# Reordering the work within one turn of a loop that runs the attention of one sequence beside the MLP of the sequence before

### What does this kernel compute?

```python
def _features(x, omega, quad_nodes, quad_weights):
    xn = x / jnp.maximum(jnp.linalg.norm(x, axis=-1, keepdims=True), 1e-12)
    proj = jnp.einsum('bhtd,rhdm->rbhtm', xn, omega)
    ...
    arg = jnp.clip(proj * sqrt_2s - s, -20.0, 20.0)
    feat = jnp.exp(arg) / np.sqrt(M).astype(np.float32)
...
def step(carry, inp):          # one chunk of 128 tokens
    kv_prod = jnp.einsum('bhtf,bhtd->bhtfd', k_ch, v_ch)
    kv_cur = jnp.cumsum(kv_prod, axis=2) + kv_state[:, :, None]
    k_cur = jnp.cumsum(k_ch, axis=2) + k_state[:, :, None]
    ctx = jnp.einsum('bhtf,bhtfd->bhtd', q_ch, kv_cur)
    den = jnp.maximum(jnp.einsum('bhtf,bhtf->bht', q_ch, k_cur), 1e-06)
    ...
# attention: out @ Wout + bout.  MLP:
h = jnp.concatenate([x, -x], axis=-1)
h = s0 * _conn_dense(k0, h)
h = jax.nn.relu(h) * 2
h = s1 * _conn_dense(k1, h)
h = jax.nn.relu(h) * 2
h = s2 * _conn_dense(k2, h)
...
x = _layernorm(x + attention(x)); x = _layernorm(x + ffn(x))
```

### What does the change do?

The work stays the same, and its order in a turn changes on all engines. Layer two now stands wholly ahead of the chunks: tile 6 ahead of the first scores, tile 7 behind them. Layer three's token tiles stand between the chunks. The second half of the last chunk's causal sum comes last in a turn, behind `turn_in` of the next sequence, and the last output projection moves into the next turn, behind its first input projection, into the bank `s_ps`. The last residual and both layer norms' scales are then made at the start of the next turn on VectorE, the norms of token tiles 0 and 1 come behind the low part of the turned layer norm, `sq` has four tiles in place of two, and GpSimd's `finish` and `keep` come one turn later and in the other order.

```diff
 
 def use_proj(c):
-    return (46, 53, 54, 55)[c]
+    return (46, 53, 54)[c]
 
 
 
 GROUPS = ((0, 0), (0, 1), (1, 0), (1, 1))
 
 
-USES = 56
-TURNS = USES // RING
+USES = 55
+
+
+def turns(bank):
+
+    return (USES - bank + RING - 1) // RING
+
+
 F_RING = 2
...
             keep(0)
             mlp_weights()
-            with pool.Fori(0, B - 1) as i:
-                unit_vectors(i + 1, (i + 1) * P_STEPS)
-                keep(i + 1)
+            unit_vectors(1, P_STEPS)
+            keep(1)
+            with pool.Fori(0, B - 2) as i:
+                unit_vectors(i + 2, (i + 2) * P_STEPS)
                 finish(i)
+                keep(i + 2)
+            finish(B - 2)
 
...
             def square(t, a):
                 taken(use_qk(t), a)
-                act.wait_ge(sq_used, a * TT + max(t - 1, 0))
-                act.activation(sq[:, t % 2, :], qk[:, t, :], ACT.Square).then_inc(sq_ready, 1)
+                act.activation(sq[:, t, :], qk[:, t, :], ACT.Square).then_inc(sq_ready, 1)
 
...
             def sequence(f, a, following):
                 if a is not None:
-                    square(0, a)
-                    square(1, a)
+                    for t in range(3):
+                        square(t, a)
                 if f is not None:
                     for k in range(KT):
                         f_full(act, F_XT + k, f)
                         act.activation(xlnT[:, k, 0, :], fring[F_XT + k][:, :], ACT.Copy, scale=X_SCALE
                                        ).then_inc(f_high, 1)
                 if a is not None:
-                    square(2, a)
-                if f is not None:
-                    hidden_first(range(2), f)
-                if a is not None:
                     square(3, a)
                 if f is not None:
-                    hidden_first(range(2, HT), f)
+                    hidden_first(range(HT), f)
                     hidden(0, f)
...
                 if f is None:
                     act.wait_ge(om_ready, 1)
-                else:
-                    hidden(1, f)
                 for g, (half, w) in enumerate(GROUPS):
...
                                            bias=col(TOP), scale=col(NEG_SQRT2S)
                                            ).then_inc(ring_drained[n % RING], 1)
-                    if f is not None and g:
+                    if f is not None:
                         hidden(1 + g, f)
...
                                            ).then_inc(feat_exp, 1)
                 if f is not None:
-                    hidden(5, f)
+                    for m in range(5, HT):
+                        hidden(m, f)
                 for c in range(TT):
...
                                 state[part, :, hl, :], s_ps[part, 0:PAIRS * 2 * HD].rearrange(
                                     "p (g c) -> p g c", g=PAIRS), ACT.Copy).then_inc(s_copied, 1)
-                    if f is not None and c in (0, 2):
-                        hidden(6 + c // 2, f)
                 if following is not None:
...
                 tt(xres[:, c, :], ring[n % RING][:, 0:EMBED], xres[:, c, :], ALU.add
                    ).then_inc(ring_drained[n % RING], 1)
-                dve.wait_ge(ring_drained[n % RING], a * TURNS + (n // RING + 1))
+                dve.wait_ge(ring_drained[n % RING], a * turns(n % RING) + (n // RING + 1))
                 steps.mark(nc.vector.bn_stats(stats[:, 1, c, :], xres[:, c, :]))
+
+            def residual_last(f, steps):
+
+                dve.wait_ge(last_filled, f + 1)
+                tt(xres[:, TT - 1, :], s_ps[:, 0:EMBED], xres[:, TT - 1, :], ALU.add).then_inc(last_drained, 1)
+                dve.wait_ge(last_drained, f + 1)
+                steps.mark(nc.vector.bn_stats(stats[:, 1, TT - 1, :], xres[:, TT - 1, :]))
 
...
                 return rsqrt(steps, scale, var, scratch)
 
-            def sequence(f, a, more, base, total):
+            def sequence(f, a, base, total):
                 steps = Steps(dve, v_step, base, total)
-                beside = f is not None and a is not None and more
                 if a is not None:
                     qkv(0, a)
-                if f is not None and a is not None:
+                if f is not None:
+
+                    residual_last(f, steps)
+                    layernorm_scales(slice(0, 2), steps).then_inc(ln_scaled, 1)
+                if a is not None:
+                    qkv(1, a)
+                if f is not None:
                     dve.wait_ge(ln_scaled, f + 1)
                     for t in range(TT):
                         layernorm_out(t)
                 if a is not None:
-                    qkv(1, a)
+                    qkv(2, a)
+                if f is not None:
+                    for k in range(KT):
+                        low(k, f, fring[F_XT + k][:, :], xlnT[:, k, 0, :], xlnT[:, k, 1, :], f_drained[F_XT + k],
+                            False)
+                if a is not None:
                     norms(0, a)
                     norms(1, a)
                     guess_norms(0, range(0, 2), a, steps)
-                if f is not None:
-                    for k in range(KT):
-                        low(k, f, fring[F_XT + k][:, :], xlnT[:, k, 0, :], xlnT[:, k, 1, :], f_drained[F_XT + k],
-                            False)
-                if a is not None:
-                    qkv(2, a)
                     qkv(3, a)
+                if f is not None:
+                    hidden_first(range(4), f)
+                if a is not None:
                     norms(2, a)
-                if f is not None:
-                    hidden_first(range(2), f)
-                if a is not None:
                     norms(3, a)
                     guess_norms(1, range(2, 4), a, steps)
                 if f is not None:
-                    hidden_first(range(2, HT), f)
-                if f is not None:
+                    hidden_first(range(4, HT), f)
                     hidden(0, f)
-                    hidden(1, f)
                 for g, (half, w) in enumerate(GROUPS):
+                    if f is not None:
+                        hidden(1 + g, f)
                     if a is not None:
...
                     if f is None and g == 3:
                         mlp_gains()
-                    if f is not None:
-                        hidden(2 + g, f)
+                if f is not None:
+                    hidden(5, f)
+                    hidden(6, f)
                 if a is not None:
                     for half in range(2):
                         mask(0, half, a)
+                if f is not None:
+                    hidden(7, f)
+                    dve.wait_ge(stored, f * 16 + 16)
                 for c in range(TT):
                     if a is not None:
                         if c < TT - 1:
                             mask(c + 1, 0, a)
+                            take_sums(c, a, steps)
+                            divide(c, a, steps)
+                            mask(c + 1, 1, a)
+                            if c:
+                                residual(c - 1, a, steps)
+                    if f is not None:
+                        residual2(c, f, steps)
+                    if a is not None and c == TT - 1:
+                        residual(c - 1, a, steps)
                         take_sums(c, a, steps)
-                        if c < TT - 1 or not beside:
-                            divide(c, a, steps)
-                        if c < TT - 1:
-                            mask(c + 1, 1, a)
-                        if c:
-                            residual(c - 1, a, steps)
-                    if f is not None and c in (0, 2):
-                        hidden(6 + c // 2, f)
-                last = a is not None and not more
-                if last:
-                    residual(TT - 1, a, steps)
-                    steps.mark(layernorm_scales(slice(1, 2), steps))
-                    steps.sync()
-                if f is not None:
-                    dve.wait_ge(stored, f * 16 + 16)
-                    for t in range(TT):
-                        residual2(t, f, steps)
-                        if beside and t == 1:
-                            divide(TT - 1, a, steps)
-                        if last:
-                            layernorm_out(t)
-                if a is not None and more:
-                    residual(TT - 1, a, steps)
-                which = slice(int(f is None), 1 + int(more))
-                layernorm_scales(which, steps).then_inc(ln_scaled, 1)
+                        divide(c, a, steps)
                 if a is None:
+                    layernorm_scales(slice(0, 1), steps).then_inc(ln_scaled, 1)
                     dve.wait_ge(ln_scaled, f + 2)
...
                     ins.then_inc(ring_filled[USE_XT + k], 1)
 
-            def project_in(t, a):
-                for n, lo, hi in ((use_qk(t), 0, 2 * EMBED), (use_v(t), 2 * EMBED, 3 * EMBED)):
+            def project_in(t, a, parts=(0, 1)):
+                for part in parts:
```

(99 more changed lines are left out.)

5 lines of the change are left out of this document (2 added, 3 removed).

### Where does the old version spend its time?

The page is one execution under the profiler, slowest core; times in us unless marked ns, Lnnn a source line. Parts: engine busy times, 40 slices in busy tenths (PEclk is TensorE's granted clock), DMA queues, the critical chain, the costliest instruction groups (busy, mean ns, idle before and its releaser), DMA issues.

```text
span 1576.4 us, 33173 instructions
## 1 busy us (share of the span) xinstructions
PE 1456.9 (92%) x12928; PEld 895.3 (57%) x12928; DVE 945.8 (60%) x2124; ACT 671.4 (43%) x1156; POOL 301.1 (19%) x542
## 2 busy tenths in 40 slices
PE   5699999999999999999999999999999999999987
PEld 3464746557474564746557474564746556474554
DVE  3674656747466583656747466584666747466563
ACT  2526163361724526164361724527154361724521
POOL 4311030401304031040401304021040401304010
PEclk8699999999999999999999999999999999999999
DMA  3000000000000000000000000000000000000000
GB/s 115 1 2 14 3 27 2 16 13 15 14 2 28 1 15 14 2 27 2 15 15 15 14 2 28 1 15 14 2 27 2 15 15 15 14 2 14 1 15 14
DMA packets 21943, 22.54 MB, mean 14 GB/s; under 512 B 3112, under 2 KB 21416, under 8 KB 21800
## 3 DMA queue, kind: packets, MB, share of 16 engines
q1 hardware_dynamic: 21536, 20.26, 4.0%
q10 hardware_dynamic: 264, 0.00, 0.0%
HBM read 11.86 MB, written 8.39 MB: 13 GB/s over the span
## 4 chain that ended last, share of the span: by engine, by line
issue 73%; POOL 16%; PE 6%; ACT 1%; DVE 1%; POOLq 1%; DMA 0%; SPq 0%; DVEq 0%
POOL xn L363 3%; PE fring L880 3%; POOL xres L374 2%; POOL rn_t L356 2%; POOL rn L360 2%; POOL y L385 2%; POOL rn_t L358 2%; POOL rn_t L354 2%; POOL y L388 1%; PE ring L838 1%; POOLq L115 1%; ACT feat L475 1%; PE fring L892 1%; ACT feat L483 1%; POOL w L395 0%
## 5 line engine op out<-in xcount | busy, mean ns | idle before, releaser
L880 PE MATMUL fring<-h,w 128*128 128x512 f16 x2048 | 482.8, 388 | 1.4
L880 PEld LDWEIGHTS fring<-h,w 128*128 128x128 f16 x2048 | 196.3, 99 | 275.8 <-issue 40.3
L592 DVE SCALAR_TENSOR_TENSOR h<-fring,h 128x512 f16<-128x512 f32 x192 | 130.0, 689 | 294.9 <-ACT h L420 293.7
L636 DVE TENSOR_TENSOR probs<-ring,causal 128x512 f32<-128x512 f32 x256 | 161.5, 677 | 130.8 <-PE ring L931 130.8
L385 POOL TENSOR_TENSOR y<-y,mv 128x512 f32<-128x512 f32 x30 | 31.9, 1062 | 1062.7 <-DVE rs L535 1062.7
L420 ACT ACTIVATE h<-fring 128x512 f16<-128x512 f32 x192 | 117.6, 613 | 203.4 <-PE fring L880 184.5
L838 PE MATMUL ring<-wqkv_sb,xT 128*128 128x512 f32 (+1 forms) x512 | 175.3, 492 | 26.2 <-issue 24.2
L931 PE MATMUL ring<-feat 64*128 64x128 f32 x2048 | 167.2, 295 | 30.7 <-DVE feat L743 19.7
L475 ACT ACTIVATE feat<-ring,cst 128x512 f32<-128x512 f32 x256 | 179.2, 799 | 8.0 <-PE ring L916 8.0
L931 PEld LDWEIGHTS ring<-feat 64*128 64x128 f32 x2048 | 132.8, 191 | 62.7 <-issue 36.7
L483 ACT ACTIVATE feat<-feat,cst 128x512 f32<-128x512 f32 x256 | 165.7, 756 | 0.0
(11 more groups left out here) (114 smaller groups left out, 1751.3 us busy)
## 6 DMA issues: line engine op xcount, KB each, us to landing
x_land<-in_x SPq DMA_DIRECT2D x16, 512.0 KB, 4.8
out<-y SPq DMA_DIRECT2D x16, 512.0 KB, 2.9
h<-in_k SPq DMA_DIRECT2D x1, 1024.0 KB, 8.0
wqkv_sb<-in_Wqkv SPq DMA_DIRECT2D x1, 768.0 KB, 6.3
h<-in_k SPq DMA_DIRECT2D x1, 512.0 KB, 5.4
bqkv_sb<-in_bqkv SPq DMA_DIRECT2D x1, 384.0 KB, 6.9
om<-in_omega SPq DMA_DIRECT2D x16, 4.0 KB, 3.5
wout_sb<-in_Wout SPq DMA_DIRECT2D x1, 256.0 KB, 2.7
```

The lines of the kernel that those rows point to most:

```text
L592: stt(dst, bank, 0.0 if relu else X_SCALE, hi, ALU.max if relu else ALU.mult, ALU.subtract).then_inc(taken, 1)
L636: tt(probs[:, 2 * half + odd, :, :], ring[n % RING][:, :].rearrange("p (h t) -> p h t", h=4), causal[:, :].unsqueeze(1).to_broadcast([P, 4 ...
L880: ins = mm(fring[n % F_RING][:, :], w1[:, k, m * P:(m + 1) * P], h0[:, k, part, :], start=(k + part == 0), stop=(k == HT - 1 and part == 1))
```

### What were the times without the change?

| what | value |
|---|---|
| time, median of 3 | 1579.79 us (1578.1 to 1580.46) |
| profiled execution, its time | 1578.13 us |
| its span | 1576.4 us |
| mean granted clock of TensorE | 0.972 |
| TensorE busy | 1456.9 us (92%) |
| VectorE busy | 945.8 us (60%) |
| ScalarE busy | 671.4 us (43%) |
| GpSimd busy | 301.1 us (19%) |

### What was expected?

TensorE, busy 92% of the span, was taken as the bound. Terms of 3.5 + 0.4 + 0.8 - 0.4 = 4.3 us in 15 turns, plus 4 us once, took 1579.8 to 1649 us; predicted 1648, range 1612 to 1675.

### Faster or slower?

Run time went up by 7.0%.

The changed kernel takes 1689.64 us (median of 4 runs, 1685.81 to 1692.33) against 1579.65 us before: a ratio of 1.0696, 95% interval 1.0671 to 1.072. The time lies above the predicted range of 1612 to 1675 us. The mean granted clock of TensorE is 0.953 in the profiled run, 0.972 before.

What follows compares the result with a forecast made beforehand.

Steps and rivals of the forecast that it cites:

- The chain of unit vectors: GpSimd's two serial rounds making xn: last xn 16.0 us behind layer one's start instead of 12.4, a loss of 3.5 us a turn.
- The fourth square: ScalarE's fourth square waits for VectorE's late qkv(3) and delays layer one's draining: estimated loss of 0.4 us a turn.
- Layer one starts later: Only the v part of the last input projection still covers the turned layer norm: loss of some 0.8 us a turn.
- The scores and layer two's tile 6: Scores' wait for clamped features (about 2.4 us a turn) mostly becomes tile 6's wait for tile 4's bank: gain 0.4 us.
- The end of the run: Last residual and layer norm no longer covered by layer three: a loss of some 4 us, once.
- The strongest way to the other side: Freed layer norm outputs pull VectorE's norms ahead of layer one; only the scores' wait goes, 2.4 us a turn: 1545 us; faster 0.07.

### Why the prediction had the direction right and the size too small

**The measured outcome and its cause.** The kernel became 7.0% slower, 1579.65 to 1689.64 us; a turn of the loop grew by 7.5 us, from 94.7 to 102.2 us on the mean of 13. The main cause is the later place of the norms, guesses and squares on VectorE and ScalarE. It starts the chain that makes the unit vectors late, a chain that runs over VectorE and GpSimd and on which TensorE waits, and it delays the draining of layer one. With the norms, guesses and squares alone put back in their old order, the kernel took 1635.56 us, 54 of the 110 us less. The second cause is the jump back to the loop's head, now right behind 32 short matmuls: with only layer three's last 16 matmuls moved behind those, the kernel took 1657.42 us, 32 us less. Both made idle time, and behind idle time TensorE's clock fell to half more often: 25 times in 13 turns in place of 10. With both put right the kernel took 1613.21 us; 76 of the 110 us were then explained by two edits.

**The chain of unit vectors: right in kind, priced 0.9 us a turn too high.** The prediction said that the last xn would come 16.0 us behind layer one's start in place of 12.4, since the first guess would come behind the low part of the turned layer norm, and 13.9 us of serial work on GpSimd hang on it. The trace shows 15.8 us. The prediction put the cost at 3.9 us a turn with the square (3.5 + 0.4, where its own 16.0 - 12.4 is 3.6); the trace has layer one, layer two's start and the transposes waiting 0.8 + 1.6 + 2.0 = 4.4 us, where layer one and the transposes waited 0.9 + 0.5 = 1.4 us before, so 3.0 us. More than half of the new idle time stands at layer two's start, where TensorE waits for VectorE to drain tiles of layer one, which it now does behind the second guess. What the prediction did not say is that both halves must come early: with only the first guess put back, GpSimd stood idle 2.5 us for the second one, the wait for xn stayed at 2.0 us a turn and the kernel took 1657.38 us. The fourth square, to which it gave 0.4 us a turn, is small indeed: with it alone put later, the kernel took 1681.87 us, 8 us less.

**Layer one starts later: right.** 0.8 us a turn was forecast and the wait for the low part of xlnT, the turned layer norm, is 0.87 us, where there was none.

**The scores and layer two's tile 6: right in kind.** The prediction said that the scores' wait for the clamped features (1.3 us, 2.4 with the shorter gaps) would turn into a wait of 2 us of layer two's tile 6 for the bank of tile 4. The wait is 1.97 us. From the end of tile 5 to the end of the scores, tile 6's own 3.6 us left out, the time fell from 4.6 to 4.0 us: 0.6 us where 0.4 was forecast. With the scores put back in front the kernel took 1702.36 us, 13 us more, and its runs were 23 us apart; how much of it the clock took in each run stays open.

**The step that failed: the sum held only waits for other engines.** Two terms that the runs show were put at nothing, without a reason.
- The jump. The first input projection of a turn has a gap whose releaser the profile calls "issue". It was there before, 24.2 us in 26 gaps (1.9 us a turn in two parts), the largest row in the list of TensorE's waits, and the prediction passed over it. After, it is 42.4 us in 13 gaps, 3.3 us each. That it belongs to the jump is seen at the last turn of the changed kernel that has both halves: it stands behind the loop, has the same order, and has no gap at all. The rows are of TensorE's timeline, the end of the causal sum and the first input projection:

```profile
1525.56 0.40 PE L968 MATMUL o_ps<-feat,state 128*32 128x128 f32 x8
1525.89 2.85 PE L843 MATMUL ring<-wqkv_sb,xT 128*128 128x512 f32 x8
```

  The same 8 matmuls take 4.39 us behind a jump, in part at half clock. What hides part of the gap is the work in front of the jump. Before, this was 8 transposes and an output projection, 12 matmuls in 2.0 us. After, it was 32 matmuls in 1.1 us. With 16 matmuls of layer three behind those, 1.9 us of work more, the gap fell from 3.3 to 2.0 us. The Trainium skill ("Runtime: NRT & Kernel Launch", "Instruction fetch mechanics") says that a taken branch to a place outside what is held must fetch it before the engine can go on. The trace agrees. Inside the gap of the changed kernel 16 KB are moved while no input or output is under way (the last figure is GB/s, over 0.25 us), which is the size of one transfer of the page's DMA queue "instruction" (136 transfers, 2.23 MB):

```profile
606.50:607.25 0.75, 0.02 (x3) 0.00 (x0) 0.66 (x1) 0.00 (x0) 0.00 (x0) 1.00 0.00 0
607.25:607.50 0.25, 0.00 (x0) 0.00 (x0) 0.22 (x2) 0.00 (x0) 0.00 (x0) 1.00 0.23 66
607.50:609.75 2.25, 0.00 (x0) 0.00 (x0) 1.14 (x4) 0.00 (x0) 0.00 (x0) 1.00 0.00 0
```

  In all 13 jumps of each kernel such a transfer starts 2.6 to 3.2 us ahead of the first input projection. What differs is how much work TensorE still has then. In the changed kernel it had been idle for 0.2 to 0.8 us already; with layer three's last matmuls moved it was at work for another 0.4 to 0.9 us, and before the change for another 1.4 to 1.5 us, as in this row of the kernel before, with TensorE busy throughout:

```profile
567.50:567.75 0.25, 0.25 (x5) 0.25 (x3) 0.25 (x1) 0.00 (x0) 0.00 (x0) 1.00 0.23 66
```

  No run changed the fetch itself, so that the gap is the fetch's rests on this timing.

- The clock. In a stretch at half clock TensorE is granted 1.2 in place of 2.4 GHz for about 3.4 us. Each costs 1.7 us by the granted clock, and 1.6 to 2.0 us by the lengths of turns that have one more or one less (93.5 and 95.1 us before, 100.4 and 102.4 us after). Before, 10 of 13 turns had one, behind the scores' wait; the change took that wait away and the stretch with it (with the scores alone put back in front, one stood behind them again in 8 of 13 turns), and made two others, behind the jump's gap and behind the waits for h and xn: 25 in 13 turns. By the mean granted clock, 0.972 of 1576.4 us and 0.953 of 1689.6 us, TensorE lost 44 us before and 79 us after. The Trainium skill ("TensorE: Matmul & The Clock Gate", "Why this matters for your kernels") warns of idle gaps between bursts that send TensorE back to the lower clock. The trace agrees, and shows it here behind a single wait of 1.3 us (the scores', before) as well as behind the jump's 3.3 us.

The jump adds 18 us of waits, and 15 more stretches at 1.7 us add 25 us: 43 us, about what lies between the forecast of 1648 and the measured 1690 us. The slips in the other terms nearly cancel: the chain, layer one and the scores measure 3.3 us a turn and not 4.3, which is 16 us less in 15 turns; the waits at the end are 2 us more; and of the 35 us that the clock took on top, some 10 us stand outside those 13 turns.

**The end of the run: forecast 4 us.** The first layer norm of the last turn now stands bare: TensorE waits 8.7 us for xln, 2.3 us for the division and 1.5 us for xlnT there, 12.5 us, against 1.4, 1.2, 3.1 and 1.1 us (for y) before, 6.8 us. That is 5.7 us. Half clock takes some 7 us more there too, an estimate from the granted clock, which is 0.93 over the last 165 us and was 0.97 over the last 156 us before.

**The strongest way to the other side** was that the layer norm's outputs, free of GpSimd's work on y, would pull VectorE forward. They did get faster, from a median of 1120 ns to 406 ns each. But the program order held the norms behind the low part of xlnT, and the 2.9 us won on four of them lay in front of a wait: in the turn traced from 604 us on VectorE then idled 0.85 us for ScalarE's half of the turned layer norm.

**What stays open.** The kernel with both repairs is still 34 us slower than the one before. TensorE's waits in it sum to 137 us over the run, against 105 us before, and suggest where: tile 6's wait (2.0 us against the scores' 1.3), the wait for xlnT (1.0 us a turn), the one inside layer one (1.2 against 0.9) and the bare end of the run. None of these was taken away in a run of its own.

### What carries over to other kernels?

A reorder of interleaved work is judged by the longest serial chain over the slower engines, from its first input to the engine that bounds: here the first guess came 3.4 us later against layer one's start, and the last xn came 3.4 us later with it. Each round of the chain has such a start: with only the first one put back early, GpSimd idled 2.5 us for the second. A gap at the loop's head that no engine explains is part of the price of the order, since the work in front of the jump hides it: in this kernel, ending a turn with 16 longer matmuls took it from 3.3 to 2.0 us. And idle time costs TensorE's clock on top, so look in the trace for the waits that have a stretch at half clock behind them and price those stretches too; but two repairs do not give the same stretch back twice.

### What did the hardware show unexpectedly?

- The stretch at half clock follows no single wait for certain. The wait of 2.0 us at layer two's tile 6 had no stretch behind it in the changed kernel and had one in 7 of 13 turns when the earlier waits were shorter. Waits fell by 1.1 us a turn with the fourth square late, while the stretches rose from 25 to 31, and the time fell by 8 us only.
- A drop does not need one long gap. The second stretch in a turn of the changed kernel stands behind waits of 1.6, 1.3 and 0.7 us with matmuls between them, the first one behind a single gap of 3.3 us, and both cost 1.7 us.
- VectorE's `tensor_scalar` that writes xln (128x256) takes 1120 ns at the median beside GpSimd's work on y and 406 ns without it. In the kernel before alone, the 43 of its 64 that ran mostly while GpSimd was busy took 1125 ns at the median, and the 21 that ran with GpSimd idle took 402 ns. The Trainium skill ("Advanced Engine Details and Errata", "VectorE Performance Modes", "Mode Summary") says that VectorE's second port to SBUF is shared with GpSimd, and that the two then block each other; the medians agree, and no run here separates the port from other causes.
